# Scan of a state-space layer: the state's product as three matmuls of split parts, and another order of GpSimd's work

## What was changed

The transposed B and the weighted x of the last block are split into a high part, a copy rounded to float32r, and a low part, the rest. ScalarE makes the high parts, VectorE the low part of B (from the PSUM bank, ahead of its masked products), GpSimd the low part of the weighted x, as the last work of its step. The product `new` is issued as three float32r matmuls. On GpSimd the weighted x of the last block moves ahead of the low part of u, and the weighted x of the third block ahead of the power. The copy of the bank BG for the other products is shorter by 128 columns.

```diff
--- before.py
+++ after.py
@@ -799,14 +799,14 @@
         IU = Q // (UNITS - 1)
         EW = (NB + 1) * HEADS
         xbd = (sb("xbd_even", [P, HEADS, NB, PD]), T["xbd"])
-        room = sb("room", [P, 2 * FCH * GN + 2 * GN - TILES * HEADS - PARTS * TILES * HEADS // 2
-                           - NB * TILES * HEADS // 2 - HEADS * NB * PD])
+        w_end = sb("w_end", [P, 2, INTER], F32R)
+        b_end = [sb(f"b_end_{b}", [P, 2, P], F32R) for b in range(2)]
         mmat = [sb(f"mmat_{b}", [P, Q, HEADS]) for b in range(2)]
         w = T["w"]
         ends = [sb(f"ends_{b}", [P, EW]) for b in range(2)]
         xdt = [sb(f"xdt_{b}", [P, INTER]) for b in range(2)]
         state = [sb(f"state_{b}", [P, INTER]) for b in range(2)]
-        bg = [sb(f"bg_{b}", [P, 2 * P + Q]) for b in range(2)]
+        bg = [sb(f"bg_{b}", [P, P + Q]) for b in range(2)]
         gs = [sb(f"gs_{b}", [P, Q]) for b in range(2)]
         tmp, y, yf, sq, u = (sb(n, [P, INTER]) for n in ("tmp", "y", "yf", "sq", "u"))
         ssum = sb("ssum", [P, 2, P])
@@ -819,7 +819,8 @@
         names = ("set_ok", "x_ok", "bg_ok", "seg_ok", "exp_ok", "m_ok", "bgs_ok", "gs_ok", "xdt_ok", "w_ok", "tmp_ok",
                  "state_ok", "from_ok", "prior_ok", "new_ok", "intra_ok", "t2_ok", "t1_ok", "y1_ok", "y_ok", "ytr_ok",
                  "yf_ok", "sq_ok", "u_ok", "uhi_ok", "ulo_ok", "half_ok", "red_ok", "out_ok", "ve_ok", "rs_ok",
-                 "res_ok", "xbd_ok", "late_ok", "dl_ok")
+                 "res_ok", "xbd_ok", "late_ok", "dl_ok", "bhi_ok",
+                 "blo_ok", "whi_ok", "wlo_ok")
         s = {n: sem("c_" + n) for n in names}
         loaded, stored, hz = sem("ffn_loaded"), sem("stored"), sem("f2_hz")
         gate_ok, up_ok, silu_ok, h_ok, h_hi, h_lo, down_ok, sum_ok = (sem("f2_" + n) for n in (
@@ -946,6 +947,7 @@
                         ins = pe.transpose(XB[:, P * g:P * g + P], cv[:, a, g, :], T["ident"][:, :])
                     ins.then_inc(s["x_ok"], 1)
                     wait(pe, "bgs_ok", a)
+                    wait(pe, "blo_ok", a)
                     pe.transpose(BG[:, 0:P], cv[:, a, 4, :], T["ident"][:, :])
                     pe.matmul(BG[:, P:2 * P], cv[:, a, 4, :], cv[:, a, 5, :], start=True, stop=True)
                     for b in range(NB):
@@ -983,12 +985,14 @@
                     for b in range(1, NB):
                         for g in range(4):
                             ins = pe.matmul(prior[Q * g:Q * g + Q, P * b:P * b + P],
-                                            bg[b_ % 2][:, P + Q * b:P + Q * b + Q], w[:, b - 1, P * g:P * g + P],
+                                            bg[b_ % 2][:, Q * b:Q * b + Q], w[:, b - 1, P * g:P * g + P],
                                             start=True, stop=True)
                     ins.then_inc(s["prior_ok"], 1)
                     if b_ < LAST:
-                        pe.matmul(new[:, :], bg[b_ % 2][:, 0:P], w[:, NB - 1, :], start=True, stop=True
-                                  ).then_inc(s["new_ok"], 1)
+                        wait(pe, "blo_ok", b_ + 1)
+                        wait(pe, "wlo_ok", b_ + 1)
+                        split_mm(pe, new[:, :], b_end[b_ % 2][:, 0, :], b_end[b_ % 2][:, 1, :], w_end[:, 0, :],
+                                 w_end[:, 1, :], True, True).then_inc(s["new_ok"], 1)
                     else:
                         wait(pe, "m_ok", (UNITS - 1) * TILES)
                         norm.pe_transpose(pe, 0)
@@ -1054,7 +1058,9 @@
                     wait(act, "bg_ok", a + 1)
                     wait(act, "gs_ok", a - 1)
                     wait(act, "new_ok", a - 1)
-                    act.activation(bg[a % 2][:, :], BG[:, 0:2 * P + Q], ACT.Copy).then_inc(s["bgs_ok"], 1)
+                    act.activation(bg[a % 2][:, :], BG[:, P:2 * P + Q], ACT.Copy).then_inc(s["bgs_ok"], 1)
+                    if a < LAST:
+                        act.activation(b_end[a % 2][:, 0, :], BG[:, 0:P], ACT.Copy).then_inc(s["bhi_ok"], 1)
                     decays(a, 0)
                     decays(a, 1)
                     decays(a, 2)
@@ -1089,6 +1095,10 @@
                     for c in range(2, 4):
                         silu(0, c)
                         high(0, c)
+                if do_a and a < LAST:
+                    wait(act, "w_ok", NB * a + 1)
+                    wait(act, "new_ok", a)
+                    act.activation(w_end[:, 0, :], w[:, NB - 1, :], ACT.Copy).then_inc(s["whi_ok"], 1)
                 if do_a:
                     decays(a, 3)
                 if do_z:
@@ -1176,6 +1186,10 @@
                         gated(0, c)
                         low(0, c)
                         dve.wait_ge(h_lo, c + 1)
+                if do_a and a < LAST:
+                    wait(dve, "bhi_ok", a + 1)
+                    dve.tensor_tensor(b_end[a % 2][:, 1, :], BG[:, 0:P], b_end[a % 2][:, 0, :].bitcast(F32), ALU.subtract
+                                      ).then_inc(s["blo_ok"], 1)
                 if do_a:
                     wait(dve, "gs_ok", a + 1)
                     wait(dve, "intra_ok", a - 1)
@@ -1245,7 +1259,7 @@
             def weighted(a, n):
                 wait(pool, "exp_ok", a * UNITS + 1)
                 wait(pool, "xdt_ok", a + 1)
-                wait(pool, "prior_ok" if n < NB - 1 else "new_ok", a)
+                wait(pool, "prior_ok" if n < NB - 1 else "wlo_ok", a)
                 r = slice(0, Q * (n + 1))
                 pool.tensor_tensor(heads(w[r, n, :]), heads(xdt[a % 2][r, :]),
                                    ends[a % 2][r, n * HEADS:(n + 1) * HEADS].unsqueeze(2)
@@ -1259,7 +1273,7 @@
                 if do_a:
                     wait(pool, "bgs_ok", a + 1)
                     wait(pool, "m_ok", (UNITS - 1) * (a - 1))
-                    pool.tensor_tensor(gs[a % 2][:, :], bg[a % 2][:, 2 * P:], T["tri"][:, :], ALU.mult
+                    pool.tensor_tensor(gs[a % 2][:, :], bg[a % 2][:, P:], T["tri"][:, :], ALU.mult
                                        ).then_inc(s["gs_ok"], 1)
                 if do_b and b_ < LAST:
                     wait(pool, "exp_ok", b_ * UNITS + 1)
@@ -1267,6 +1281,8 @@
                     pool.tensor_tensor(heads(tmp[:, :]), heads(state[b_ % 2][:, :]),
                                        ends[b_ % 2][:, NB * HEADS:].unsqueeze(2).broadcast_to([P, HEADS, PD]), ALU.mult
                                        ).then_inc(s["tmp_ok"], 1)
+                if do_a and a < LAST:
+                    weighted(a, NB - 1)
                 if do_z:
                     wait(pool, "uhi_ok", z + 1)
                     wait(pool, "out_ok", z)
@@ -1276,16 +1292,18 @@
                 if do_a:
                     weighted(a, 0)
                     weighted(a, 1)
+                    weighted(a, 2)
                 if z == LAST:
                     norm.pool_rstd(pool, 1)
                 if do_z:
                     wait(pool, "ve_ok", z + 1)
                     wait(pool, "res_ok", z)
                     pool.tensor_tensor(rstd[:, :], ve[:, :], T["m_half"][:, 0:1], ALU.pow).then_inc(s["rs_ok"], 1)
-                if do_a:
-                    weighted(a, 2)
                 if do_a and a < LAST:
-                    weighted(a, 3)
+                    wait(pool, "whi_ok", a + 1)
+                    wait(pool, "new_ok", a)
+                    pool.tensor_tensor(w_end[:, 1, :], w[:, NB - 1, :], w_end[:, 0, :].bitcast(F32), ALU.subtract
+                                       ).then_inc(s["wlo_ok"], 1)
                 if a == LAST - 1:
                     norm.pool_rstd(pool, 0)
                 if b_ == LAST:
```

## What the kernel has to compute

```python
def step(state, inp):
    dA_t, dtx_t, B_t, C_t = inp          # 64 heads of 8 channels, 128 states
    state = state * dA_t[..., None, None] + jnp.einsum('bgcp,bgn->bgcpn', dtx_t, B_t)
    y_t = jnp.einsum('bgn,bgcpn->bgcp', C_t, state)
    return (state, y_t)
...
y = jnp.moveaxis(ys, 0, 1) + D.reshape(1, 1, G, HPG, 1) * x
yg = y.reshape(b, l, G, INTER // G)
var = jnp.mean(jnp.square(yg), axis=-1, keepdims=True)
yn = (yg * lax.rsqrt(var + EPS)).reshape(b, l, INTER) * norm_w
out = yn * jax.nn.silu(z)
return out @ out_proj_w
```

## Baseline

| what | value |
|---|---|
| median of 3 runs | 520.37 us (520.03 to 521.06) |
| the profiled execution, its own time and span | 520.26 us, 518.5 us |
| TensorE, VectorE, ScalarE, GpSimd busy over the span | 91%, 72%, 55%, 31% |
| 300.0 to 321.6 us: TensorE, VectorE, ScalarE, GpSimd busy | 20.48, 18.04, 13.54, 14.71 us |
| granted clock in the same stretch | 1.00 |
| L1250, weighted x on GpSimd | 63 of 1073 ns |
| L1118, masked product on VectorE | 64 of 685 ns |
| L1273, low part of u on GpSimd | 16 of 1311 ns, mostly behind a wait for ScalarE (1.80 us at 319.31) |
| 245 to 400 us: TensorE ahead of L978 with nothing to wait for ("issue") | 2.9 us in 4 times |
| 245 to 400 us: TensorE (matmul) ahead of L884, released by VectorE's masked product | 0.7 us in 4 times |
| L990, `new` | 15 products, two records each, from 245.0 to 399.0 us |

### Its profile

The page is one execution under the profiler, slowest core; times in us unless marked ns, Lnnn a source line. Parts: engine busy times, 40 slices in busy tenths (PEclk is TensorE's granted clock), DMA queues, the critical chain, the costliest instruction groups (busy, mean ns, idle before and its releaser), DMA issues.

```text
span 518.5 us, 17137 instructions
## 1 busy us (share of the span) xinstructions
PE 473.4 (91%) x7486; PEld 396.9 (77%) x7486; DVE 374.4 (72%) x739; ACT 284.1 (55%) x513; POOL 160.3 (31%) x216
## 2 busy tenths in 40 slices
PE   4899999999989995987899999999978999999996
PEld 3657797988878884865788778787767778898986
DVE  6998846476779999934778888788859866556442
ACT  3658535353418989878556665567645433323331
POOL 1100040203041111114667576676746310000000
PEclk9999999999989998996999999999989999999999
DMA  8960080000000000100000000000350000101011
GB/s 199 232 220 1 0 345 1 0 3 1 0 1 0 3 0 0 47 16 3 6 4 5 4 4 6 4 5 4 138 214 4 4 2 0 42 1 40 1 41 42
DMA packets 7163, 21.31 MB, mean 41 GB/s; under 512 B 688, under 2 KB 5296, under 8 KB 6448
## 3 DMA queue, kind: packets, MB, share of 16 engines
q1 hardware_dynamic: 6688, 18.05, 10.4%
q10 hardware_dynamic: 400, 2.16, 1.8%
HBM read 12.87 MB, written 6.55 MB: 37 GB/s over the span
## 4 chain that ended last, share of the span: by engine, by line
PE 32%; issue 10%; POOL 8%; ACT 3%; DVE 2%; POOLq 0%; DVEq 0%; ACTq 0%
POOL w L1250 5%; PE intra L894 4%; PE seg L884 2%; PE yo L1007 2%; PE XB L978 1%; POOL tmp L1267 1%; PE new L990 1%; PE seg L879 1%; PE XB L68 1%; PE BG L68 1%; PE yo L70 1%; PE yo L69 1%; PE yo L68 1%; PE intra L68 1%; PE intra L70 1%
## 5 line engine op out<-in xcount | busy, mean ns | idle before, releaser
L1250 POOL TENSOR_TENSOR w<-xdt,ends 32x512 f32<-32x512 f32 (+3 forms) x63 | 66.5, 1073 | 4.3 <-PE prior L985 2.9
L646 DVE SCALAR_TENSOR_TENSOR cv<-pre,vec,cv 128x512 f32<-128x512 f32 x72 | 53.0, 751 | 4.8 <-ACT cv L684 3.1
L1034 ACT ACTIVATE seg<-seg 128x512 f32<-128x512 f32 x64 | 35.8, 577 | 30.8 <-PE seg L884 30.6
L1118 DVE TENSOR_TENSOR mmat<-seg,gs 128x512 f32<-128x512 f32 x64 | 42.5, 685 | 12.2 <-ACT seg L1034 12.2
L514 POOL TENSOR_TENSOR n_rstd<-n_ve,m_half 128x4 f32<-128x4 f32 x12 | 13.0, 1086 | 121.2 <-DVE n_ve L509 121.1
L884 PEld LDWEIGHTS seg<-abk,m_seg 96*32 96x32 bf16 x2048 | 21.3, 99 | 23.0 <-DVE mmat L1118 13.8
L68 PE MATMUL pj<-n_xT,win 128*128 128x512 f32 x88 | 35.3, 401 | 2.2 <-PEq L130 2.2
L1047 ACT ACTIVATE f_hT<-f_h 128x512 fp32r<-128x512 f32 (+1 forms) x24 | 15.2, 632 | 40.2 <-DVE f_h L1129 40.2
L70 PE MATMUL pj<-n_xT,win 128*128 128x512 f32 x88 | 35.0, 397 | 0.0
L884 PE MATMUL seg<-abk,m_seg 96*32 96x64 bf16 x2048 | 28.0, 199 | 7.5 <-issue 2.8
L69 PE MATMUL pj<-n_xT,win 128*128 128x512 f32 x88 | 34.7, 395 | 0.0
(11 more groups left out here) (263 smaller groups left out, 1449.2 us busy)
## 6 DMA issues: line engine op xcount, KB each, us to landing
wgu_dram<-wgu SPq DMA_DIRECT2D x1, 2816.0 KB, 8.2
wgu<-wgu_dram SPq DMA_DIRECT2D x1, 2816.0 KB, 10.4
out<-x_res SPq DMA_DIRECT2D x4, 512.0 KB, 2.9
x_res<-in_x SPq DMA_DIRECT2D x1, 1536.0 KB, 24.0
wd_dram<-wd SPq DMA_DIRECT2D x1, 1536.0 KB, 11.6
wd<-wd_dram SPq DMA_DIRECT2D x1, 1536.0 KB, 13.7
gu_idx<-in_gu ACTq DMA_DIRECT2D x4, 352.0 KB, 8.1
gu_idx<-in_gu SPq DMA_DIRECT2D x4, 352.0 KB, 12.7
```

Of the source, the lines that this page charges most:

```text
L646: dve.scalar_tensor_tensor(dst, pre[:, x, k:k + GN].rearrange("p (t c) -> p t c", c=P), cw[:, x, k:k + 1], dst, ALU.mult, ALU.add).then_in ...
L1034: act.activation(seg[u_ % 2][:, :, :], seg[u_ % 2][:, :, :], ACT.Exp).then_inc(s["exp_ok"], 1)
L1118: dve.tensor_tensor(mmat[a % 2][:, i, :], seg[u_ % 2][:, :, :], gs[a % 2][:, i].unsqueeze(2).broadcast_to([P, IU, HEADS]), ALU.mult).then_ ...
L1250: pool.tensor_tensor(heads(w[r, n, :]), heads(xdt[a % 2][r, :]), ends[a % 2][r, n * HEADS:(n + 1) * HEADS].unsqueeze(2) .broadcast_to([Q * ...
```

## Measured

The kernel now needs 0.65% more time.

The change made the kernel slower: 524.58 us as a median of 7 runs (524.01 to 525.81), against 520.95 us of the kernel before in the same comparison; the ratio is 1.0065, with a 95% interval of 1.0047 to 1.0082. That is about 3.4 us, or 0.65%.

What follows compares the result with a forecast made beforehand. TensorE, busy 20.5 of 21.6 us, was taken to bound a step, nearly tied with VectorE's masked product. Smooth steps +2.0, stalled and first steps -2.4, net -0.4 us and a little more from GpSimd: 519.8 us, range 516.5 to 523.5.

Steps and rivals of the forecast that it cites:

- That the masked product and the old product for the state are ready at about the same time: Smooth scan step: next segment weights start at 309.74, VectorE's first masked product, which they need, ends at 309.68; both tied.
- The faster product gains about 0.4 us where TensorE is late: TensorE's state product: three new matmuls about 0.2 us apart, 0.65 to 0.7 us in all, gain about 0.4 us.
- The subtraction on VectorE costs 0.2 to 0.28 us on the tied path: VectorE, straight ahead of the masked product: an added 128x128 subtraction puts 0.2 to 0.28 us on the tied path.
- On GpSimd the early product merely fills a wait: GpSimd: the early weighted x of the last block fills the 1.8 us wait ahead of u's low part.
- About 8 smooth steps lose 0.25 us and about 5 stalled ones and the first gain 0.4: Sum over the scan's steps: smooth ones +2.0 us, stalled ones and the first -2.4 us, net -0.4 us.
- ScalarE's copies fit the slack: ScalarE: a copy of about 0.6 us fits, barely, into the slack ahead of its third segment.
- The way named as strongest to slower: Stalls hide nothing, all 13 steps lose 0.28 us on the masked product: +3.6, 524.0 us; slower overall had chance 0.34.

## Review

### Why the prediction was wrong

The prediction was 519.8 us with 516.5 to 523.5; measured were 524.58 us, ratio 1.0065. Two of its steps failed: the faster product's gain of 0.4 us in the steps in which TensorE was late, which the sum counted six times (-2.4 us) and of which nothing came, and the early product on GpSimd, which it put at no cost to VectorE.

**The main cause.** The change lengthens VectorE's chain between the transposes of y and the first masked product, which TensorE needs for the segments behind the product for the state. The shortest time from the transposes to those segments (called the way below) rose from 4.11 to 4.45 us, TensorE's idle time in front of them from 0.7 us in 4 steps to 4.5 us in 11. With only this lengthening put into the kernel before (a subtraction ahead of the masked product, an extra product on GpSimd beside VectorE's product with the gate; the old product for the state, no copies on ScalarE) the time was 1.0062 of before, 1.0037 to 1.0086, the slowdown of the whole change. With only ScalarE's copies added it was 1.0001 (0.9972 to 1.0031), with only the faster product 1.0003 (0.9979 to 1.0027). So the lengthening by itself is enough for the slowdown; that taking it out of the changed kernel gives the time back was not shown (below).

The traces show how it acts. The same ten steps of the scan, at full granted clock, were read in ten kernels, with parts of the change put in or taken out. The shortest step follows the way: 10.05 us where the way is 4.1, 10.22 at 4.26, 10.25 at 4.30, 10.40 at 4.45 and 10.50 at 4.56. So the way is a floor under a step. Together the ten steps took 105.2 to 106.2 us in the five kernels whose way is 4.1 us, and 106.9 to 109.2 us in the five with a longer one.

**That the masked product and the old product for the state are ready at about the same time** was right. But the prediction read from it that each step counts one side only: the steps that VectorE sets lose, those that TensorE sets gain. The longer chain now sets most of the latter too: TensorE waits for the masked product in 11 steps, so a faster product has nothing to give there.

**The faster product gains about 0.4 us where TensorE is late**: mis-sized, and the largest miss of the sum. From its start to the next segments the old product took 1.05 us and the new one 0.9 us, so 0.15 us. The prediction took three spacings of 0.2 us, from starts printed to a tenth of a microsecond, and left out that the second matmul starts 0.33 us behind the first and that the segments stand another 0.32 us behind the third (starts at 332.52, 332.85, 333.09 and 333.41 in a step of the changed kernel). The product alone, without any preparation, gained nothing measurable (1.0003; a gain of more than 1.1 us is excluded).

**The subtraction on VectorE costs 0.2 to 0.28 us on the tied path**: about right. Moved behind the second masked product, it gave back 0.19 us of the way.

**On GpSimd the early product merely fills a wait**: this is the step that failed in kind. GpSimd was idle there, but VectorE was not idle beside it: its product with the gate, which reads two operands from SBUF, rose from 0.69 to 1.11 us in the 11 steps in which the early product runs beside it. In one step of the changed kernel GpSimd worked from 308.45 to 309.53, the product with the gate started at 308.96 and ended at 310.08, 0.55 us behind GpSimd's end; in all 11 steps it ended 0.55 us behind. The trace before the change held one such case: a product with the gate of 1.21 us, beside GpSimd's decay of the old state, which again ended 0.55 us behind GpSimd. With the early product moved back behind the low part of u, the product with the gate took 0.69 us again. 0.15 us of the stretch reach the way; the rest hides behind the wait for ScalarE's square. By the Trainium skill, page "SBUF — State Buffer", section "Who interferes with whom", a VectorE instruction with two SBUF inputs contends with a GpSimd instruction that reads SBUF, and the one that comes second stands until the first is through. By that, the trace agrees: the end follows GpSimd's, though by 0.55 us and not by the full 0.69, and the masked products, with one operand in PSUM, took 1.27 us for two beside GpSimd's low part of u (from 310.82) and 1.28 us before.

**About 8 smooth steps lose 0.25 us and about 5 stalled ones and the first gain 0.4**: both sizes and the count were off. The floor of a step rose by 0.35 us. Where TensorE sets the step, the gain is 0.15 us, and it sets 3 of 15 now. Ten steps grew by 0.69 us in all, since most steps before were longer than the floor already.

**ScalarE's copies fit the slack**: right for the steady steps. Not seen was the first step, where ScalarE has none: it grew from 10.95 to 11.49 us.

**The way named as strongest to slower** (all 13 steps lose on the masked product, 524.0 us) had half of the mechanism: the subtraction and not the contention. That its number is close is in part luck: it counts 0.28 us in each of 13 steps, and the ten steps read grew by 0.07 us each on average.

**What stays open.** Undoing both of VectorE's additions in the changed kernel brought the way back to 4.10 us and ten steps to 105.85 us, but the time only to 1.0046 (1.0021 to 1.0071), and with ScalarE's copy moved as well to 1.0035 (1.0012 to 1.0058). So adding the chain costs what the change costs, but removing it from the changed kernel was not shown to give that back. In these traces what is left lies outside the ten steps, in stretches that differ from execution to execution: the first and last steps, with low granted clock, and TensorE's waits without a visible releaser (9.9 us before, 8.3 in the changed kernel, 12.5 with both additions undone). Not tried alone was GpSimd's low part of the weighted x, 1.27 us in each step. With both additions undone it ended 2.4 us or more ahead of the product that reads it, and GpSimd still stood 26.1 us in 13 waits for ScalarE, so that trace shows no path on which it would cost; but no run excludes it. What holds the last 0.35 to 0.46% was not settled. Also, the ten steps account for only 0.69 us of the slowdown in the two traces (1.8 us by the means of the two groups of five, 107.6 and 105.8 us, the first with one kernel at 109.2), out of 3.4 us.

### What to carry to other kernels

Where two engines reach a join at nearly the same time, expect little of a faster instruction on one of them (here 1.0003), and expect an addition on the other to raise the shortest possible step by its full size (here 0.35 us); steps that are longer for another reason lose less. Look for what else the next instruction waits for before pricing the gain. An idle slot on GpSimd was not free here, because VectorE read two operands from SBUF in it: read the two timelines side by side, and look in the trace for a single stretched instruction of that kind. Price a replaced instruction from its start to the start of its successor on the engine, in a row with hundredths, not by the spacing inside a long run of the same kind.

### What the hardware showed that was not expected

- VectorE's product of two SBUF tiles of 128x512 took 0.69 us alone and 1.11 us beside a GpSimd product that started half a microsecond earlier; it ended 0.55 us behind GpSimd's product each time.
- Three float32r matmuls of 128x128 by 128x512 behind other work took 0.9 us to the next weights, one plain float32 matmul of the same size 1.05 us.
- TensorE stood 8.3 to 12.5 us in some 160 us of the scan, in each of the ten kernels, for nothing that the trace shows, up to 3.2 us at once.
